# Table build and second round of a token-tower kernel: tiles 8 to 15 projected directly, table stores on SyncE, maxima inside the steps, the second round's outputs on ACT

## The chip, the cores and the metric

The kernel runs on one core of a Trainium2 chip. Its engines are TensorE (PE: matmuls, and transposes through an identity), VectorE (DVE), ScalarE (ACT), GpSimd (POOL) and SyncE (SP, which only issues transfers). Each has its own instruction stream, which it works through in order; semaphores tie them together. ACT and SP each have a queue of transfers, and POOL has one for indirect gathers. The metric is the device time of one execution, in microseconds (us).

## The reference

For 16 sequences of 512 tokens the reference computes, cut to what matters:

```python
h = b + sum(Wt[k][ctx[..., k]] for k in range(4))    # order-4 token table, 1024 wide
x = layernorm(h) @ Win.T + bin                       # 128 wide
for each of 4 layers:
    y = silu(layernorm(x)); x = x + sconv(y) * scl   # complex exponential scan over the sequence
    x = x + W2 @ silu(W1 @ layernorm(x) + b1) + b2   # 512 wide
h = h + layernorm(x) @ Wout.T + bout                 # back to 1024
h = h + layernorm(h) @ (W + sum_e w_e Bf_e A_e).T + bias   # dense 1024 x 1024 with 16 low-rank terms
```

The first weights (1024 x 4100, the token table) are given once; `h` has 8192 rows.

## The kernel before, in words

The 8192 rows are 64 tiles of 128; a round is two sequences, that is 8 tiles (`STEPS`), and there are 8 rounds and a last one that only ends things. Each round has eight steps `k`. A step does the convolution half of one layer for one sequence and the feed-forward half (FFN) of the layer before for the other; from the second round on it also ends one tile of the round before (`tau`): output projection, `end_sum` into `h2`, normalising, the dense product, `out_half` (columns 0 to 511) and, a step later, the late half into `oh`. The tile of step `k` takes `h2[k % 2]`, so `end_sum` (L1274) waits for the transfer of tile `tau - 2` out of it (`s_out`). All five engines' streams are written out in Python, in one fixed order per step.

The token rows of a tile are gathered and added up by POOL (`tokens`, four gathers of 128 rows each, `q` = 0 to 3) into a slot of the ring `G` of 16 slots, which ACT has filled with the bias row before (`fill`). A slot has 1024 columns of sums and 128 columns of the projection to `Win`. The projection is linear, so a projected table can be gathered as well: set-up multiplies the token table by `Win` (in `table_half`, block by block), and the result is written to `ptab` and to `comb_lo` and `comb_hi`, tables in memory that hold a token row and its projection side by side, for the gathers of the later rounds (`whole`). Their token rows are copied there by SP (`copy_rows`, 16 copies of 256 or 257 rows, DRAM to DRAM).

All of this set-up runs inside the first round, next to the eight steps of its layers:

- The table's input comes in eight blocks of 512 columns, each in two halves (`block_in`, SP, 1 MB each), into two buffers `wblk` in the memory of the dense weights `we`. PE makes half products (`table_half(i)`, `i` = 0 to 17, placed by `HALVES`: a list for each step and each of three places in it, where the second, `set_up(1)`, stands before the transpose that gives `c_yT`, and the third, `set_up(2)`, at the step's end). ACT copies each product (`table_block`, placed by `BLOCKS`), PE transposes it, and ACT copies the rows and stores them (`rows_copied`), on its own queue.
- Tiles 0 to 7 are projected directly on PE, by eight transposes and eight products of 128 columns a tile (`direct`), in set-up for tiles 0 to 3 and in step 1 for 4 to 7. Tiles 8 to 15 gather their projection from `ptab` (`projected`, placed by `EARLY_PROJECTED` and `LATE_PROJECTED`), their token rows by `EARLY_TOKENS`.
- The dense weight is the sum of `ffn_wt` and the low-rank product (`lora(i)` on PE, eight column blocks, placed by `LORA`; `lora_sum` and `lora_low` on DVE, `dense_high` on ACT). Its scale needs the largest magnitudes of `lora_a`, `lora_b`, the bias and `ffn_wt`: `largest_lora` stands on DVE at the end of step 4, `largest_dense` and `largest_known` at the end of step 5.

POOL also computes every reciprocal root (`rstd`: `rs_c` for the convolution, `rs_f` for the FFN), in order with its gathers.

Of the kernel before, what the change touches and what calls it, by code (L numbers as in the profile page):

```python
# [33 lines left out]
for _n, _w in (("ln1_w", 4), ("ln1_b", 4), ("phz_re", 4), ("phz_im", 4), ("lc_re", 4), ("lc_im", 4),  # L34
# [26 lines left out]
    [[], []],  # L61
]
EARLY_PROJECTED = [
    [[], []],
    [[], []],
# [6 lines left out]
]  # L72
LATE_PROJECTED = [[(-4, 3)], [(-3, 3), (-2, 3), (-1, 3)]]
STATS = [[-2, -1], [], [], [0], [1], [2], [3], [4, 5]]
STATS_FIRST = [[], [], [], [0, 1], [2, 3], [], [], [4, 5]]
HALVES = {0: ([0, 1], [], [2, 3]), 1: ([4, 5], [], [6, 7]), 2: ([8], [9], [10, 11]), 3: ([12], [13], [14, 15, 16, 17])}
BLOCKS = {2: [4, 5], 3: [6, 7, 8]}
COPY_ORDER = [(q, n) for q in (2, 3, 0, 1) for n in range(4)]
LORA = {5: ([], [0], [1]), 6: ([], [2], [3]), 7: ([4, 5], [6], [7])}
LORA_EARLY = {6: [0, 1], 7: [4, 5]}  # L80
LORA_LATE = {6: [2, 3], 7: [6, 7]}
LORA_ORDER = [1, 2, 3, 4, 5, 6, 7, 0]

def program(nc, idx, tok_wt, tok_w, cols, tok_b, win, bin_, w1t, w2t, woutt, bout, ffn_wt, ffn_bias,
# [10 lines left out]
    with ctx:  # L95
# [6 lines left out]
        def sem(name):  # L102
# [56 lines left out]
        wblk = [[we[:, 4 * b + 2 * n:4 * b + 2 * n + 2, :, :].rearrange("p a b c -> p (a b c)").bitcast(f32).rearrange("p (v j) -> p v j", v=4)  # L159
                 for n in range(2)] for b in range(2)]  # L160
        wtail = sb("wtail", [P, VC, ORDER])
        dg = sb("dg", [P, 4])
        GT = [AR[:, HV * n:HV * n + HV] for n in range(2)]
        ptT = [AR[:, VOCAB + HV * n:VOCAB + HV * n + HV] for n in range(2)]
        pt_rows = [AR[:, 2 * VOCAB + HV * n:2 * VOCAB + HV * n + HV].rearrange("p (t d) -> p t d", t=4) for n in range(2)]
# [7 lines left out]
        tmp_late = [lb[1][:, HV * n:HV * n + HV] for n in range(2)]  # L173
# [20 lines left out]
        def pcol(name, n=0, w=1):  # L194
# [3 lines left out]
        s_par, s_idx, s_rows, s_win, s_w1, s_wo, s_w2, s_weff, s_lora, s_bo = (  # L198
            sem(n) for n in ("par_in", "idx_in", "rows_in", "win_in", "w1_in", "wo_in", "w2_in",
                             "ffnw_in", "lora_in", "bout_in"))  # L200
# [26 lines left out]
        s_dT, s_dc, s_dp = sem("direct_turned"), sem("direct_copied"), sem("direct_product")  # L227
# [23 lines left out]
        class Round:  # L251
# [30 lines left out]
            def early_projected(self, k, part):  # L282
                if self.n == 0:
                    return self.tiles(EARLY_PROJECTED[k][part])
                return self.tiles(LATE_PROJECTED[part]) if self.n == 1 and k == 0 else []

# [29 lines left out]
        def _(sp):  # L316
# [17 lines left out]
            sp.dma_start(wtail[:, :, :], tokv[:, :, 8 * 512:ROWS]).then_inc(s_wt, 16)  # L334
            sp.wait_ge(s_g[STEPS - 1], 16)
# [9 lines left out]
            sp.wait_ge(s_dp, STEPS * 2)  # L345
            sp.wait_ge(s_ptt, 9)
            sp.dma_start(la, lora_a).then_inc(s_lora, 16)
# [5 lines left out]
            sp.wait_ge(s_turns, 2)  # L353
            for q in range(KC):
                sp.dma_start(lb[q], lora_bt[:, q, :]).then_inc(s_lora, 16)
            sp.wait_ge(s_ptp, 16)
            for v in range(0, VC, 2):
                sp.dma_start(weff[:, v:v + 2, :], ffn_wt[:, v:v + 2, :]).then_inc(s_weff, 16)

# [11 lines left out]
            def body(r):  # L371
                for k in range(r.steps()):
                    if r.end_late(k):
# [3 lines left out]
                    if r.end_mm(k):  # L377
# [17 lines left out]
        def _(pool):  # L395
# [22 lines left out]
            def projected(t, q):  # L418
# [8 lines left out]
                after(pool, s_gp[t % STEPS], 64 * (t // STEPS - 1) + 16 * q)  # L427
                gather(G[:, t % RING, VOCAB:WIDE], ptab[0:(q + 1) * (VOCAB + 1), :], idx_sb[:, t, q:q + 1], s_gp[t % STEPS])

            def whole(t, q):  # L430
# [7 lines left out]
                if t < 3 * STEPS:  # L438
                    pool.wait_ge(s_gp[t % STEPS], 64 + 32)
# [30 lines left out]
            def body(r):  # L470
                p = r.p
                for k in range(STEPS):
                    def gathers(part):
# [3 lines left out]
                        for t, q in r.early_projected(k, part):  # L477
                            projected(t, q)
# [55 lines left out]
        def _(act):  # L534
# [13 lines left out]
            for t in range(TPS, RING):  # L548
                fill(t)

            def direct_copied(s):

                for n in range(STEPS * s, STEPS * s + STEPS):
# [8 lines left out]
            def rows_copied(b):  # L562
# [5 lines left out]
                if b < 8:  # L568
                    nc.scalar.activation(pt_rows[b % 2].rearrange("p t d -> p (t d)"), FW[:, HV * (b % 2):HV * (b % 2) + HV], ACT.Copy).then_inc(s_ptr, 1)
                    act.wait_ge(s_ptr, b + 1)  # L570
                    nc.scalar.dma_start(ptab[512 * b:512 * b + 512, :].rearrange("(t p) d -> p t d", p=P), pt_rows[b % 2]).then_inc(s_ptd[b % 2], 16)
                    if b < 4:
# [919 lines left out]
```

## Time and profile before

| | |
|---|---|
| runs | 1834.8 us median of 3 (1834.56 to 1841.73) |
| profiled execution | 1834.54 us, its span 1832.7 us |
| PE, DVE, ACT, POOL busy | 83%, 73%, 28%, 53% of the span |
| largest groups on PE | dense product, three lines of 1024 matmuls, 391.5 us each |
| transfers | 232.86 MB, of which gathers 148.92 MB |

The page gives each engine's busy time over the whole span, and in 40 slices of 45.8 us. The stages differ, so what a change is worth must be read in its own stage, from the timeline of the engine that waits there and from what ended the wait. In the rows below, a timeline row is: start in us, duration in us, engine, line of the kernel, operation, output<-inputs, shape, how often, and in brackets how long the engine was idle before and what ended that. SPq and ACTq rows are issues of transfers.

### The profile page before, as it was taken

How to read it: one execution, taken by the hardware profiler on the slowest of the kernel's cores; microseconds unless marked ns; L12 is line 12 of the kernel's file. 1: busy time of each engine (PE TensorE's matmuls, PEld its weight loads, DVE VectorE, ACT ScalarE, POOL GpSimd, SP SyncE). 2: the span in 40 equal slices, each digit the busy share in tenths (PEclk: the TensorE clock that was granted, in tenths of full speed). 3: DMA queues.
4: the chain of work that ended last, by engine and by line, in shares of the span. 5: the costliest groups of instructions: out<-in, count | busy, mean ns of one | idle time of the engine just before them, and what ended most of it. 6: DMA issues, size and time to landing. Idle time of an engine off the chain costs nothing.

```text
span 1832.7 us, 21134 instructions
## 1 busy us (share of the span) xinstructions
PE 1525.0 (83%) x6867; PEld 784.3 (43%) x6867; DVE 1340.4 (73%) x3224; ACT 519.1 (28%) x704; POOL 966.8 (53%) x989
## 2 busy tenths in 40 slices
PE   3478746754099889998999899989998999899999
PEld 2343313322045444544554455445544554455444
DVE  7555466573088878888888888878888888888553
ACT  4222221222033333333333333333333332222300
POOL 5636665444077756656665666565656665322100
PEclk8798867878599999999999999999999999999999
DMA  9979995335067747775776577657755775000011
GB/s 225 230 227 233 248 291 98 100 106 134 35 128 135 145 88 140 138 147 95 136 146 130 95 148 146 121 105 151 146 114 107 146 145 109 24 29 24 24 46 46
DMA packets 87029, 232.86 MB, mean 127 GB/s; under 512 B 9084, under 2 KB 23684, under 8 KB 86024
## 3 DMA queue, kind: packets, MB, share of 16 engines
q0 software_dynamic: 43776, 148.92, 45.7%
q1 hardware_dynamic: 34664, 78.40, 11.8%
q10 hardware_dynamic: 8480, 4.20, 0.8%
q8 instruction: 55, 0.90, 0.2%
q14 instruction: 54, 0.44, 0.1%
HBM read 193.73 MB, written 54.55 MB: 135 GB/s over the span
## 4 chain that ended last, share of the span: by engine, by line
DVE 29%; PE 22%; DMA 16%; POOL 15%; issue 10%; another core or an unknown queue 4%; ACT 3%; POOLq 0%; DVEq 0%; SPq 0%; ACTq 0%
DVE conv L1300 5%; POOL G L408 5%; DMA G<-comb_hi,idx_hi 4%; PE TF L894 4%; DMA G<-tok_wt,idx_sb 4%; DVE st_e L1132 3%; DVE AR L1274 3%; DMA out<-AR 3%; PE FW L705 3%; POOL rs_c L458 3%; POOL rs_f L458 2%; DVE ezT L1287 2%; ACT ezT L674 2%; PE FO L876 2%
## 5 line engine op out<-in xcount | busy, mean ns | idle before, releaser
L876 PE MATMUL FO<-we,ezT 128*128 128x512 f16 x1024 | 391.6, 382 | 0.0
L877 PE MATMUL FO<-we,ezT 128*128 128x512 f16 x1024 | 391.5, 382 | 0.0
L878 PE MATMUL FO<-we,ezT 128*128 128x512 f16 x1024 | 391.5, 382 | 0.0
L894 PE MATMUL TF<-fg,w 128*128 128x512 f32 x512 | 244.0, 599 | 0.0
L621 ACT ACTIVATE conv<-TC,par 128x512 f32<-128x512 f32 x64 | 49.8, 777 | 489.3 <-PE TC L705 488.5
L408 POOL DMA_INDIRECT G<-comb_lo,idx_sb x80 | 138.1, 1726 | 87.6 <-ACT G L538 36.0
L1300 DVE TENSOR_TENSOR_SCAN conv<-sm,conv 128x512 f32<-128x512 f32 x128 | 171.7, 1382 | 9.5 <-POOL conv L514 9.2
L408 POOL DMA_INDIRECT G<-comb_hi,idx_hi x96 | 158.2, 1648 | 34.8 <-issue 25.9
L669 ACT ACTIVATE fg<-F1a,b1p,sm 128x512 f32<-128x512 f32 x128 | 99.3, 776 | 226.9 <-PE F1a L801 226.5
L408 POOL DMA_INDIRECT G<-tok_wt,idx_sb x80 | 132.4, 1655 | 47.6 <-DMA G<-tok_wt,idx_sb 32.5
L456 POOL TENSOR_TENSOR ve_c<-mv_c,eps_t 128x4 f32<-128x4 f32 x64 | 15.1, 236 | 268.0 <-DVE mv_c L1138 267.7
L878 PEld LDWEIGHTS FO<-we,ezT 128*128 128x128 f16 x1024 | 100.9, 99 | 123.0 <-issue 3.8
L456 POOL TENSOR_TENSOR ve_e<-mv_e,eps_t 128x1 f32<-128x1 f32 x64 | 27.3, 427 | 235.6 <-DVE mv_e L1138 233.1
L1287 DVE SCALAR_TENSOR_TENSOR ezT<-FW,ezT 128x1024 f16<-128x1024 f32 x64 | 78.3, 1223 | 97.3 <-ACT ezT L674 96.9
L705 PE MATMUL TC<-ident,conv 128*128 128x128 f32 x512 | 81.4, 283 | 81.5 <-DVE conv L1143 72.1
L877 PEld LDWEIGHTS FO<-we,ezT 128*128 128x128 f16 x1024 | 101.0, 99 | 103.9 <-issue 3.8
L876 PEld LDWEIGHTS FO<-we,ezT 128*128 128x128 f16 x1024 | 101.1, 99 | 101.5 <-issue 3.5
L1274 DVE SCALAR_TENSOR_TENSOR AR<-FW,sm,G 128x1024 f32<-128x1024 f32 x64 | 82.2, 1284 | 83.3 <-DMA out<-AR 71.3
L894 PEld LDWEIGHTS TF<-fg,w 128*128 128x128 f32 x512 | 98.8, 193 | 81.3 <-issue 63.2
L669 ACT ACTIVATE fg<-F1b,b1p,sm 128x512 f32<-128x512 f32 x128 | 99.0, 773 | 79.0 <-PE F1b L801 79.0
L799 PE MATMUL F1a<-fzh,w1h 128*128 128x512 f16 x128 | 50.7, 396 | 83.3 <-DVE fzl L1197 75.2
L705 PEld LDWEIGHTS TC<-ident,conv 128*128 128x128 f32 x512 | 64.0, 145 | 127.1 <-DVE conv L1143 78.7
(231 smaller groups left out, 2969.8 us busy)
## 6 DMA issues: line engine op xcount, KB each, us to landing
we<-tok_w SPq DMA_DIRECT2D x16, 1024.0 KB, 23.6
out<-AR SPq DMA_DIRECT2D x64, 256.0 KB, 4.3
out<-oh SPq DMA_DIRECT2D x64, 256.0 KB, 3.8
comb_hi<-tok_wt SPq DMA_DIRECT2D x6, 1024.0 KB
comb_lo<-tok_wt SPq DMA_DIRECT2D x6, 1024.0 KB
we<-ffn_wt SPq DMA_DIRECT2D x4, 1024.0 KB, 18.3
comb_hi<-tok_wt SPq DMA_DIRECT2D x2, 1028.0 KB
comb_lo<-tok_wt SPq DMA_DIRECT2D x2, 1028.0 KB
```

What stands on the lines that cost most here:

```text
L408: nc.gpsimd.indirect_dma_start(dst, None, table, bass.IndirectOffsetOnAxis(ap=rows.bitcast(u32), axis=0), compute_op=ALU.add).then_inc(don ...
L458: nc.gpsimd.tensor_tensor(rs[n][:, q], ve[n][:, q], mhalf[:, 0:tiles], ALU.pow).then_inc(rssem, 1)
L669: nc.scalar.activation(fg[:, c, :], F1[c % 2][:, :], ACT.Silu, bias=b1p[:, FC * Lf + c:FC * Lf + c + 1], scale=wds[:, 1:2]).then_inc(f_g, 1)
L705: last = nc.tensor.transpose(dst[:, P * t:P * t + P], src[:, P * t:P * t + P], ident[:, :])
L876: mm(FO[:, o], zh, we[:, v, 0, o], start=v == 0, stop=False)
L877: mm(FO[:, o], zh, we[:, v, 1, o], start=False, stop=False)
L878: last = mm(FO[:, o], zl, we[:, v, 0, o], start=False, stop=v == VC - 1)
L894: return mm(TF[:, :], w2[:, Lf, c, :], fg[:, c, :], start=c == 0, stop=c == FC - 1)
L1132: last = V.bn_stats(st[n][:, t, 6 * q:6 * q + 6], src(t)[:, q * w:q * w + w])
L1274: V.scalar_tensor_tensor(out=h2[k % 2], in0=FW[:, :], scalar=wds[:, 2:3], in1=G[:, tau % RING, 0:VOCAB], op0=ALU.mult, op1=ALU.add).then_i ...
L1287: V.scalar_tensor_tensor(out=ezT[k % 2][:, 1, :], in0=FW[:, :], scalar=ZUP, in1=ezT[k % 2][:, 0, :], op0=ALU.mult, op1=ALU.subtract).then_ ...
L1300: V.tensor_tensor_scan(dst, rb, src, u0[:, L:L + 1], ALU.mult, ALU.add).then_inc(c_scan, 1)
```

## The change

- Tiles 8 to 15 are projected on PE like tiles 0 to 7 (`DIRECT`): 8 and 9 in step 5, 10 and 11 in step 6, 12 to 15 in the second round's first step. ACT copies the result into their slots of `G` (`s_dg`). The 32 gathers from `ptab` for these tiles are gone, and their token gathers come later.
- The table's rows are stored by SP (`rows_out`), between its loads of blocks, and no longer by ACT. Blocks with odd numbers are loaded into ring slots 12 to 15, which are filled only in step 4; so half of the dense weights can be loaded earlier.
- `HALVES`, `BLOCKS` and the `LORA` tables are spread over other places; no half product stands before `c_yT` any more, and the table's end goes to step 4. Lora 6 and 7 end in the second round.
- `largest_lora` is cut in two (`lora_b` and the bias in step 4, `lora_a` in step 5); these and `largest_dense` stand before `ffn_sum`, and `largest_known` in step 6.
- In the second round tiles 0 to 5 are sent out by ACT; SP does so from tile 6 on.

```diff
-HALVES = {0: ([0, 1], [], [2, 3]), 1: ([4, 5], [], [6, 7]), 2: ([8], [9], [10, 11]), 3: ([12], [13], [14, 15, 16, 17])}
-BLOCKS = {2: [4, 5], 3: [6, 7, 8]}
+HALVES = {0: ([], [], [0, 1, 2, 3]), 1: ([4, 5], [], [6, 7]), 2: ([8], [], [9, 10, 11]), 3: ([12], [], [13, 14, 15]), 4: ([16], [], [17])}
+BLOCKS = {1: [2, 3], 2: [4, 5], 3: [6, 7], 4: [8]}
+DIRECT = {(0, 5): [8, 9], (0, 6): [10, 11], (1, 0): [12, 13, 14, 15]}
-LORA = {5: ([], [0], [1]), 6: ([], [2], [3]), 7: ([4, 5], [6], [7])}
-LORA_EARLY = {6: [0, 1], 7: [4, 5]}
-LORA_LATE = {6: [2, 3], 7: [6, 7]}
+LORA = {5: ([], [], [0, 1]), 6: ([], [2], [3, 4]), 7: ([], [5], [6, 7])}
+LORA_EARLY = {(0, 6): [0, 1], (0, 7): [3, 4], (1, 0): [6, 7]}
+LORA_MID = {6: [2], 7: [5]}
...
+            sp.wait_ge(s_lo, 2)
             for b in range(2, 8):
                 block_in(b)
-
-            sp.wait_ge(s_lo, 2)
-            sp.dma_start(bias_row, ffn_bias.partition_broadcast(P)).then_inc(s_bf, 16)
...
+                if b >= 3:
+                    rows_out(b - 3)
+                if b == 3:
+                    sp.dma_start(bias_row, ffn_bias.partition_broadcast(P)).then_inc(s_bf, 16)
+                    sp.dma_start(lb[1], lora_bt[:, 1, :]).then_inc(s_lb, 16)
+                if b == 4:
+                    for v in range(0, VC // 2, 2):
+                        sp.dma_start(weff[:, v:v + 2, :], ffn_wt[:, v:v + 2, :]).then_inc(s_weff, 16)
+            sp.wait_ge(s_turns, 2)
+            sp.dma_start(lb[0], lora_bt[:, 0, :]).then_inc(s_lb, 16)
+            rows_out(5)
+            rows_out(6)
+            sp.wait_ge(s_ptp, 16)
+            for v in range(VC // 2, VC, 2):
+                sp.dma_start(weff[:, v:v + 2, :], ffn_wt[:, v:v + 2, :]).then_inc(s_weff, 16)
+            rows_out(7)
+            rows_out(8)
             sp.wait_ge(s_ptt, 9)
-            sp.dma_start(la, lora_a).then_inc(s_lora, 16)
             for b in range(2):
                 sp.wait_ge(s_ptd[b], 64)
...
+            sp.dma_start(la, lora_a).then_inc(s_lora, 16)
...
+                    if r.n == 1 and k >= 2:
+                        act.wait_ge(e_out, 2 * (tau - 2) + 1)
+                        nc.scalar.dma_start(out[bass.ds((tau - 2) * P, P), 0:HV], h2[k % 2][:, 0:HV]).then_inc(s_out[k % 2], 16)
...
+                    tiles = r.direct(k)
+                    if tiles:
+                        direct_copied(tiles[0], tiles[-1])
+                        act.wait_ge(s_dp, 2 * tiles[-1] + 2)
+                        nc.scalar.activation(G[:, tiles[0]:tiles[-1] + 1, VOCAB:WIDE], TC[:, 0:P * len(tiles)].rearrange("p (t d) -> p t d", d=P), ACT.Copy).then_inc(s_dg, 1)
...
+                    if r.direct(k):
+                        pe.wait_ge(c_h, u + 1)
+                        direct_tiles(r.direct(k))
```

## Rows read from the trace of the kernel before

**Rows 1.** Slices of the page: busy tenths of PE and of the DMA engines.

```profile
PE   3478746754099889998999899989998999899999
DMA  9979995335067747775776577657755775000011
```

**Rows 2.** Windows: stretch, length, busy time by engine, clock, DMA share, GB/s.

```profile
131.00:195.00 64.00, 44.29 (x123) 21.52 (x124) 27.52 (x76) 9.37 (x15) 36.66 (x27) 0.84 0.92 224
195.00:217.00 22.00, 16.05 (x48) 7.33 (x47) 15.16 (x26) 6.34 (x9) 17.52 (x15) 0.92 1.10 292
...
370.00:388.00 18.00, 8.92 (x31) 4.47 (x32) 15.70 (x50) 5.72 (x10) 7.69 (x9) 0.62 0.60 192
...
450.00:460.00 10.00, 0.00 (x0) 0.00 (x0) 0.00 (x0) 0.00 (x0) 0.00 (x0) 0.50 0.06 26
```

**Rows 3.** Timeline of DVE around the hole in the second round.

```profile
423.94 0.74 DVE L1365 SCALAR_TENSOR_TENSOR AR<-FO,sm,AR 128x512 f32<-128x512 f32 x1
...
500.75 1.28 DVE L1274 SCALAR_TENSOR_TENSOR AR<-FW,sm,G 128x1024 f32<-128x1024 f32 x1 [67.27 <-DMA out<-AR]
```

**Rows 4.** Timeline of SP's queue: the copies, then the first output.

```profile
242.12 88.23 SPq L366 DMA_DIRECT2D comb_hi<-tok_wt  x8
330.39 115.92 SPq L364 DMA_DIRECT2D comb_lo<-tok_wt  x8
446.36 39.80 SPq L380 DMA_DIRECT2D out<-AR  x1
```

**Rows 5.** Transfers: issues, KB, median us to landing (last row: 400 to 440).

```profile
AR<-lora_a SPq DMA_DIRECT2D x1, 1024.0 KB, 7.9
...
out<-AR SPq DMA_DIRECT2D x55, 256.0 KB, 4.2
...
G<-tok_wt,idx_sb POOLq DMA_INDIRECT x3, 9.1
```

**Rows 6.** Timeline of DVE: the normalised rows of four steps.

```profile
160.65 1.11 DVE L1143 TENSOR_SCALAR conv<-hA,mv_c,rs_c 128x128 f32<-128x128 f32 x4 [11.45 <-POOL rs_c L458]
...
198.53 1.11 DVE L1143 TENSOR_SCALAR conv<-hB,mv_c,rs_c 128x128 f32<-128x128 f32 x4 [14.99 <-POOL rs_c L458]
...
375.70 1.08 DVE L1143 TENSOR_SCALAR conv<-hA,mv_c,rs_c 128x128 f32<-128x128 f32 x4
...
402.92 1.11 DVE L1143 TENSOR_SCALAR fz<-hA,mv_f,rs_f 128x128 f32<-128x128 f32 x4 [5.21 <-POOL rs_f L458]
```

**Rows 7.** Timeline of ACT: a store it issues, and step 4's `x_conv`.

```profile
218.48 0.38 ACTq L571 DMA_DIRECT2D ptab<-AR  x1
...
232.88 0.78 ACT L621 ACTIVATE conv<-TC,par 128x512 f32<-128x512 f32 x1 [0.87 <-ACT AR L581]
```

**Rows 8.** Timeline of PE: half products, direct products, step 7's turn.

```profile
92.80 6.29 PE L756 MATMUL FO<-we,ezT 128*128 128x512 f32 x8 [6.50 <-DMA we<-tok_w]
...
119.34 2.05 PE L781 MATMUL TC<-ezT,AR 128*128 128x128 f32 x16 [0.25 <-ACT AR L556]
...
128.86 2.05 PE L781 MATMUL TC<-ezT,AR 128*128 128x128 f32 x16 [0.25 <-ACT AR L556]
...
145.81 7.03 PE L756 MATMUL FO<-we,ezT 128*128 128x512 f32 x16
...
331.73 1.12 PE L705 MATMUL TC<-ident,conv 128*128 128x128 f32 x4 [7.66 <-DVE conv L1143]
```

**Rows 9.** Chain that ended last: four of a lora's twelve matmuls.

```profile
278.23 1.72 PE FO L817 x4
```

**Rows 10.** Timeline of DVE: the maxima, and lora sums.

```profile
249.22 1.22 DVE L1334 TENSOR_REDUCE sm<-lz 128x1 f32<-128x1024 f32 x1 [4.45 <-DMA ezT<-lora_bt]
250.48 0.75 DVE L1336 TENSOR_SCALAR AR<-AR,sm 128x1024 f32<-128x1024 f32 x1
...
282.48 9.24 DVE L1349 TENSOR_REDUCE sm<-we 128x1 f32<-128x2048 f32 x4
...
365.84 1.23 DVE L1319 TENSOR_TENSOR FW<-we,FW 128x1024 f32<-128x1024 f32 x1 [3.23 <-PE FW L818]
```

More of the change, by code:

```diff
@@ L172, in program @@
         tmp = [fg[:, 2 * n:2 * n + 2, :].rearrange("p a b -> p (a b)") for n in range(2)]
-        tmp_late = [lb[1][:, HV * n:HV * n + HV] for n in range(2)]
+        tmp_late = [lb[0][:, HV * n:HV * n + HV] for n in range(2)]
         nsel, mix = oh[:, 0:P], oh[:, P:2 * P]
@@ L280, in early_tokens, with direct, lora_early @@
                 return self.tiles(EARLY_TOKENS[k][part]) if self.n == 0 else []
[L282 to L285, printed above, removed]
+            def direct(self, k):
+                return DIRECT.get((self.n, k), [])
+            def lora_early(self, k):
+                return LORA_EARLY.get((self.n, k), [])
             def stats_at(self, k):
@@ L547, in _, with direct_copied @@
             nc.scalar.activation(rad, mag, ACT.Tanh).then_inc(s_rad, 1)
-            for t in range(TPS, RING):
+            for t in range(TPS, RING - TPS):
                 fill(t)
-            def direct_copied(s):
-                for n in range(STEPS * s, STEPS * s + STEPS):
+            act.wait_ge(s_bp, 1)
+            def direct_copied(first, last):
+                for n in range(2 * first, 2 * last + 2):
                     act.wait_ge(s_dT, n + 1)
@@ L634, in body @@
                         x_conv()
[L635 removed]
+                    for i in r.lora_early(k):
                         dense_high(i)
@@ L662, in body @@
                         refill()
+                    if r.n == 1 and k >= 2:
+                        act.wait_ge(e_out, 2 * (tau - 2) + 2)
+                        nc.scalar.dma_start(out[bass.ds((tau - 2) * P, P), HV:VOCAB], oh[:, :]).then_inc(s_out_b, 16)
                     if r.ffn(k):
@@ L681, in body @@
                         nc.scalar.activation(fy[:, :], TF[:, :], ACT.Identity, bias=pcol("b2", Lf)).then_inc(f_y, 1)
+                    tiles = r.direct(k)
[3 more added lines that the diff above has]
+                        nc.scalar.activation(G[:, tiles[0]:tiles[-1] + 1, VOCAB:WIDE], TC[:, 0:P * len(tiles)].rearrange("p (t d) -> p t d", d=P), ACT.Copy).then_inc(s_dg, 1)
                     if r.end(k) and (k == 0 or r.ffn_first(k)):
                         end_high()
+                    if r.first and k == 1:
+                        direct_copied(TPS, STEPS - 1)
+                        x_conv()
+                    for i in r.at(LORA_MID, k):
+                        dense_high(i)
                     for b in r.at(BLOCKS, k):
                         table_block(b)
-                    if r.first and k == 1:
-                        direct_copied(1)
-                        x_conv()
-                        table_block(2)
-                        table_block(3)
-                    for i in r.at(LORA_LATE, k):
-                        dense_high(i)
+                    if r.first and k == 4:
+                        act.wait_ge(s_ptp, 16)
+                        for t in range(RING - TPS, RING):
+                            fill(t)
                     if k < 2:
@@ L769, in direct, with direct_tiles @@
                     pe.wait_ge(c_h, 1)
-                for t in range(TPS):
-                    tile = TPS * s + t
-                    pe.wait_ge(s_g[tile], 64)
+                direct_tiles(range(TPS * s, TPS * s + TPS))
+            def direct_tiles(tiles):
+                for t, tile in enumerate(tiles):
+                    pe.wait_ge(s_g[tile % STEPS], 64 * (tile // STEPS + 1))
                     for half in range(2):
@@ L842, in z_conv @@
                         after(pe, c_h, u)
+                        after(pe, s_dg, len([n for n in DIRECT if n < (r.n, k)]))
                         turn(TC, cz, TPS).then_inc(c_zT, 1)
@@ L1336, in largest_lora, with largest_lora_a @@
                             chain(V.tensor_scalar(lb[q], lb[q], lw[:, q:q + 1], None, ALU.mult))
+                            chain(V.tensor_reduce(wpart[:, q:q + 1], lb[q], AX.X, ALU.max, apply_absolute_value=True))
+                        chain(V.tensor_tensor(dmaxp[:, 2:3], wpart[:, 0:1], wpart[:, 1:2], ALU.max))
+                    def largest_lora_a():
+                        dve.wait_ge(s_lora, 16)
+                        for q in range(KC):
                             chain(V.tensor_scalar(la[:, q, 1:VOCAB], la[:, q, 1:VOCAB], la[:, q, 0:1], None, ALU.subtract))
@@ L1371, in body @@
                     if end and k == 0:
+                        for i in r.lora_early(k):
+                            lora_sum(i)
                         low_halves(True, False)
+                        for i in r.lora_early(k):
+                            lora_low(i)
+                        if r.n == 1:
+                            ones()
                         if layers:
@@ L1405, in body @@
                         if r.first and k == 6:
+                            largest_known(2, dmax)
                             dense_scale()
-                        for i in r.at(LORA_EARLY, k):
+                        for i in r.lora_early(k):
                             lora_sum(i)
@@ L1420, in body @@
                             back()
-                        for t in r.stats_at(k):
+                        for t in r.stats_at(k) if not r.first else []:
                             tile_stats(t)
```

126 lines of the change are left out of this document (58 added, 68 removed), and 19 rows, old and new, of tables (EARLY_PROJECTED, EARLY_TOKENS).

## The prediction

> **What bounds the kernel now.** I read the profile from the whole to the stage. The 40 slices come first: TensorE (PE) is 90% busy from about 500 us to the end, half busy before about 370 us, and at zero around 460 us; the DMA line is at nine tenths for the first 280 us [rows 1]. So three stages have three limits. From about 500 us on PE is the bound, and the change leaves that work alone. The first round, to about 370 us, is a chain of eight steps that wait for table loads, for POOL and for set-up work. Between them, inside the second round, lies a hole.
>
> The windows show the hole: in 450 to 460 no engine works, and DMA moves 26 GB/s at a share of 0.06, one of its sixteen engines [rows 2]. The timeline of VectorE (DVE) names its end: it stood 67.3 us before L1274, for the `out` transfer that must leave `h2` [rows 3]. The DMA queue of SyncE (SP) says why: from 242 to 446 us it issues sixteen copies of table rows, DRAM to DRAM, and `out` of tile 0, ready at 424.7 us [rows 3], is issued behind them [rows 4]. The DVE and POOL rows of the first round then show which wait ends last in each step [rows 6].
>
> The profiled execution took 1834.5 us, 1832.7 of them its span; the median of the runs is 1834.8, so I add to and take from 1834.5.
>
> **The hole (outputs on ACT).** In the second round tiles 0 to 5 leave by the queue of ACT, which no longer has anything else on it. Each step adds two DMA issues to ACT, about 0.4 us each (the nearest: ACT's own table stores) [rows 7]; ACT is 28% busy, and its waits before them (`e_out`) are reached when DVE has just signalled them, so `x_conv`, queued behind the first, does not wait longer. What a transfer on ACT's queue takes beside the copies no row shows. Below: an output of the later rounds lands in 4.2 us [rows 5]. Above: gathers that ran beside the copies, on POOL's queue, landed in 9.1 us [rows 5]; they shared every engine with the copies and were not held up 67 us, and an ACT transfer is nearest to them. DVE wants `h2` back some 8.8 us after `out_half` (424.7 to 433.5, which is the 500.75 of L1274 less its wait [rows 3]). So 67.3 us goes, and I give back 3 us (0 to 10) for a few late landings in the steps that still run beside copies.
>
> **Steps 0 to 3 (halves behind the turn, SP stores, fewer gathers).** In step 0 DVE waited for `c_yT`, which stood behind two table halves; the halves now come behind it. But PE needs the same halves before step 1's FFN, and the second one waits for its load until 92.8 us either way [rows 8]: I take 1.5 us.
>
> Into step 2, DVE waited 11.45 us for POOL, stuck in its gathers; none is left in step 1. Next late are PE's halves of step 1, the last two done at 152.8 [rows 8], less the 1.5: 10 us earlier in all. In step 2 half 9 (3.5 us, half of the two in that row) leaves the path to `c_yT`, but 9, 10 and 11, 10.5 us, now stand before step 3's `z_conv`. Their loads: from about 140 us SP's queue must bring blocks 4 and 5, half the dense weights and two stores, 6.8 MB, beside five gathers of 0.52 MB, 9.4 MB; the stretch 131 to 195 moved 224 GB/s, the one after it 292 [rows 2]; at 260 that is 36 us, to 176, and the last half with its turn ends at 180. Before, POOL held step 3's products until 198.5 with a wait of 14.99 us [rows 6]. Gain so far 19 us (16 to 23 by those two rates).
>
> In step 3 half 13 leaves the path in the same way and 13 to 15 stand behind it. Before, ACT's `x_conv` of step 4 came at 232.88, behind its own table stores [rows 7]; now PE's turn is at about 208 and ACT is through its last block at 210: 23 us. The stores that ACT issued now cost it nothing, but `rows_copied` waits for SP's stores of two blocks ago, which stand in that queue behind a later block's load. PE waits for that same load before, so this is covered if the load is in time; uncovered, a store's 0.5 MB costs 2 us a step at 260 GB/s.
>
> **The maxima (steps 4, 5, 6).** Before, step 4 ended with 4.45 us waiting for `lora_bt` and 9.8 us of reductions and scalings [rows 10]. Now step 4 has the half on `lora_b` and the bias (three reductions of 1.22, two scalings of 0.75: 5.3 us): 23 + 4.45 + 4.5 = 32 us. Step 5 has the other half, 5.5 us, two tiles' statistics, 2.9, and the same 9.2 us over the dense weights [rows 10], all before `ffn_sum`; PE's part of that step has long ended, so they stay on DVE's path. What leaves it is lora 0, twelve f32 matmuls of 128x512 at 0.43 us, 5.2 us [rows 9]. Gain 32 + 5.2 - 5.5 - 2.9 = 29. `lora_a` is issued when all rows are stored, by my sum at 235 to 242, and lands 8 us later [rows 5], about when DVE gets there.
>
> Step 6 pays 1.5 us for `largest_known`, now in front of its scale. Its tail gets two direct tiles, 3.2 us each by the distance of the products of four (119.34 to 128.86) [rows 8], and one lora more, 11.6 us of PE work, where PE stood idle 7.7 us before step 7's turn [rows 8]: 4 us later, and 1 more for `dense_high`, which waits on ACT behind the direct copies. Gain 29 - 1.5 - 5 = 22. Step 7 loses two loras ahead of its FFN, 10.4 us, and at its tail the 3.2 us for which DVE waited for lora 7 [rows 10]: 36 us at the start of the second round, whose `z_conv` was at 375.7 [rows 6].
>
> **Direct tiles in the second round's first step.** Lora 6 and 7 add 6.3 us of sums and low halves to DVE (five passes like that of 1.23 us) [rows 10]. Then four direct tiles, 12.7 us, or about 15 if PE's clock is granted at half, as it was on average 0.62 in 370 to 388 [rows 2], stand between `c_h` and `z_end`; behind `z_end` wait ACT's refill of tile 16, POOL's two gathers for it and only then `rs_f`. Gone are POOL's four projected gathers, which put 5.2 us before `fz` [rows 6]. By links: before, `fz` without that wait would have come at 397.7; take off 36, add 6.3, and it is 368; the direct tiles, 14, and the turn, copy, fill and gathers behind them, 4 more than stands there now, put `fz` at 386 in place of 402.9. So of 36 us 17 are left (5 to 27).
>
> **Sum.** 1834.5 - 17 - 67.3 + 3 = 1753 us.
>
> **Rivals.** First: the hole stays, because the outputs, though on ACT's queue, wait for the copies on the engine that both use. For it speaks that in the hole one engine alone was busy [rows 2]; against it, the gathers' 9.1 us [rows 5]. The copies start at about 240, as before at 242, so `out` would land near 500 again, and all that is gained before is lost in the wait: 1825 to 1837, no change. The Trainium skill, page "DMA: Bandwidth & Descriptors", section "Issuing engines are not separate DMA queues", says that transfers of SP, ACT and POOL run on the same 16 engines, so that several issuers save only the issue time. By that rule the move itself gives nothing, which is this rival; the trace agrees with the interleaving and not with this conclusion, since what held the output was its place in one queue.
>
> Second, on the other side: the same, and the copies start later than before. They stand behind `lora_a`, and that behind every row store. If the blocks of steps 2 to 4 each come at the 224 GB/s of rows 2 and each `rows_copied` waits its 2 us and more, `lora_a` goes out 20 to 30 us late, and `out` lands at 520 to 530: 1855 to 1865. It decides from a start of the copies at about 251 us, 9 us after today's.
>
> Third: the hole goes, but the first round gains nothing, because loads at nine tenths of DMA set its length, not POOL: 1770 to 1785. For it speaks the DMA line [rows 1]; against it, that DVE's two longest waits there name POOL, and that DMA falls to a third from 282 us on.
>
> Fourth: outputs land late, 20 us each, for the three or four steps beside the last copies: 1753 + 40 = about 1790.
>
> **Chances.** The forecast 0.74, the third 0.11, the fourth 0.06, the first 0.06, the second 0.03. The forecast's own range is 1740 to 1768 by its bounds (5 to 27, 0 to 10); to leave out no more than two in ten it takes in the third and a better first round: 1732 to 1786. About half a per cent, 9 us, is what a measurement of this kernel tells from no change. Faster: forecast, third and fourth, 0.91; same: the first, 0.06; slower 0.03.
>
> **What would show it.** L1274 of the second round shows no wait over 10 us, and PE is above eight tenths in the slice around 430 us. The copies begin near 240 us. DVE's L1143 shows no wait of over 5 us for `rs_c` in steps 2 and 3. The second round's first `z_conv` is near 340 us and its second step's `fz` near 386; L1274 of tile 2 near 417. A wait of DVE or ACT for a store of rows in steps 1 to 4, or `out` landing in over 15 us, would make it wrong, as would a new long wait when SP issues its first output behind copies that now share their engine with a working round.

## The result, and the profile after

The changed kernel takes 1767.6 us (median of 4 runs, 1766.3 to 1770.9) against 1835.7 for the kernel before beside it: ratio 0.9625, 95% interval 0.960 to 0.965. The profiled span is 1766.1 us against 1832.7, so 66.6 us shorter. The forecast was 1753, its range 1732 to 1786.

The slices of the changed kernel's page, PE and DMA, 44 us each:

```profile
PE   3478867779986899989998999899989998999999
DMA  9977996347964567747683777377747773000011
```

The zero of PE around 460 us [rows 1] is gone; PE is at eight or nine tenths from about 400 us on, with one dent, the 6 of the slice from 530 to 574 us. That dent is not in the kernel before.

DVE's timeline of the changed kernel, with L1299 the `end_sum` that was L1274:

```profile
332.67 1.08 DVE L1168 TENSOR_SCALAR conv<-hA,mv_c,rs_c 128x128 f32<-128x128 f32 x4
...
368.47 1.23 DVE L1312 SCALAR_TENSOR_TENSOR ezT<-FW,ezT 128x1024 f16<-128x1024 f32 x1 [13.08 <-ACT ezT L684]
374.68 1.12 DVE L1168 TENSOR_SCALAR fz<-hA,mv_f,rs_f 128x128 f32<-128x128 f32 x4 [3.47 <-POOL rs_f L476]
...
384.26 1.28 DVE L1299 SCALAR_TENSOR_TENSOR AR<-FW,sm,G 128x1024 f32<-128x1024 f32 x1
...
405.38 1.28 DVE L1299 SCALAR_TENSOR_TENSOR AR<-FW,sm,G 128x1024 f32<-128x1024 f32 x1
...
515.98 1.11 DVE L1168 TENSOR_SCALAR conv<-hB,mv_c,rs_c 128x128 f32<-128x128 f32 x4 [7.16 <-POOL rs_c L476]
...
548.22 1.12 DVE L1168 TENSOR_SCALAR conv<-hA,mv_c,rs_c 128x128 f32<-128x128 f32 x4 [6.15 <-POOL rs_c L476]
...
570.02 1.28 DVE L1299 SCALAR_TENSOR_TENSOR AR<-FW,sm,G 128x1024 f32<-128x1024 f32 x1 [7.95 <-DMA out<-AR]
```

The kernel before, tile 8's `end_sum`:

```profile
643.09 1.28 DVE L1274 SCALAR_TENSOR_TENSOR AR<-FW,sm,G 128x1024 f32<-128x1024 f32 x1 [0.47 <-PE FW L837]
```

Read the one against the other. The second round begins at 332.67 for 375.70, its second step's `fz` comes at 374.68 for 402.92 [rows 6], so 28.2 us of first-round lead reach it. `end_sum` of tile 2 stands at 405.38 for 500.75 [rows 3], with no wait: a lead of 95.4 us, of which 67.2 are the hole. Tile 6 still leads by 93.2. Then something takes back: three waits around the end of the second round (7.16, 6.15 and 7.95 us, 21.3 together), and tile 8's `end_sum` is at 570.02 for 643.09, a lead of 73.1. From there it wears off slowly, to 66.6 at the end.

SP's queue in the changed kernel says what is still under way there:

```profile
234.00 86.26 SPq L384 DMA_DIRECT2D comb_hi<-tok_wt  x8
320.30 138.83 SPq L382 DMA_DIRECT2D comb_lo<-tok_wt  x8
535.48 17.06 SPq L398 DMA_DIRECT2D out<-AR  x1
552.58 3.31 SPq L394 DMA_DIRECT2D out<-oh  x1
```

The sixteen copies are issued until 459 us, 13 us later than before [rows 4] though they start 8 us earlier, and the first output that SP issues, at 535, takes 17 us only to be issued. A window of 335 to 350 us (columns as in [rows 2]) shows how they run:

```profile
335.00:350.00 15.00, 9.31 (x31) 4.38 (x31) 14.46 (x18) 8.24 (x13) 2.48 (x2) 0.66 0.06 26
```

26 GB/s at a share of 0.06, the numbers of the hole in the kernel before [rows 2]: one DMA engine of sixteen is working.

### The profile page after: what moved, and what is told of

It reads as the page before. It is cut to its first block, busy times and chain, and to the rows that moved or that the text cites. A ratio compares the mean times of both kernels' runs of the same rounds, so it can differ in the third digit from the quotient of the medians.

```text
span 1766.1 us, 21484 instructions
## 1 busy us (share of the span) xinstructions
PE 1550.6 (88%) x7059; PEld 805.8 (46%) x7059; DVE 1342.6 (76%) x3224; ACT 528.6 (30%) x723; POOL 918.8 (52%) x957
## 4 chain that ended last, share of the span: by engine, by line
DVE 28%; PE 22%; DMA 20%; POOL 15%; issue 10%; ACT 4%; SPq 0%; POOLq 0%; DVEq 0%; ACTq 0%
DMA G<-comb_hi,idx_hi 5%; DVE conv L1325 5%; DMA out<-AR 5%; POOL G L426 4%; PE TF L916 4%; DVE st_e L1157 3%; DVE AR L1299 3%; PE FW L722 3%; POOL rs_c L476 3%; DMA G<-tok_wt,idx_sb 2%; POOL rs_f L476 2%; DMA G<-tok_w 2%; DVE ezT L1312 2%; DMA G<-ptab,idx_sb 2%; DMA G<-comb_lo,idx_sb 2%
## 5 line engine op out<-in xcount | busy, mean ns | idle before, releaser
L679 ACT ACTIVATE fg<-F1a,b1p,sm 128x512 f32<-128x512 f32 x128 | 99.5, 777 | 229.0 <-PE F1a L821 228.6
L474 POOL TENSOR_TENSOR ve_e<-mv_e,eps_t 128x1 f32<-128x1 f32 x64 | 31.1, 487 | 185.6 <-DVE mv_e L1163 183.4
L530 POOL TENSOR_TENSOR conv<-conv,cosT 128x512 f32<-128x512 f32 x64 | 93.4, 1459 | 56.0 <-ACT conv L625 56.0
L1299 DVE SCALAR_TENSOR_TENSOR AR<-FW,sm,G 128x1024 f32<-128x1024 f32 x64 | 82.1, 1284 | 25.9 <-DMA out<-AR 12.3
```

Source lines behind the costliest of these rows:

```text
L530: nc.gpsimd.tensor_tensor(cxc, cx, cosT[:, L, :], ALU.mult).then_inc(c_rot, 1)
L679: nc.scalar.activation(fg[:, c, :], F1[c % 2][:, :], ACT.Silu, bias=b1p[:, FC * Lf + c:FC * Lf + c + 1], scale=wds[:, 1:2]).then_inc(f_g, 1)
L1299: V.scalar_tensor_tensor(out=h2[k % 2], in0=FW[:, :], scalar=wds[:, 2:3], in1=G[:, tau % RING, 0:VOCAB], op0=ALU.mult, op1=ALU.add).then_i ...
```

## The experiments

A suspect stood in the code: of the sixteen copies twelve have 256 rows and four have 257. The Trainium skill, page "DMA: Bandwidth & Descriptors", section "Why a DMA increments its semaphore by 16 and not by 1", says that a transfer is spread over the largest number of engines, up to 16, that divides the size of the slowest dimension on both of its sides. By it 256 rows take 16 engines, and 257, a prime, one. The two windows at a share of 0.06 agree; the first four experiments test it.

### 1. The four copies split (changed kernel)

```python
def last_row(q):                       # new
    row = (VOCAB + 1) * q + VOCAB
    table, at = (comb_lo, row) if q < 2 else (comb_hi, row - HALF)
    sp.dma_start(table[at:at + 1, 0:VOCAB], tok_wt[row:row + 1, :]).then_inc(s_cw[q], 16)
for q, n in COPY_ORDER:
    copy_rows(q, n)                    # now 256 rows, whatever n
    if n == 3:
        last_row(q)
```

The waits on `s_cw` go from 64 to 80.

> The changed kernel, with each of the four copies of 257 rows made as 256 rows and 1 row. Theory: a copy of 257 rows runs on one DMA engine, as the window of 450 to 460 us of the kernel before shows (26 GB/s at a share of 0.06), and it is these four that are still on the way at 560 us, in front of SP's first output and of POOL's gathers from the copied table. Split, the last copy lands before 400 us, DVE's waits of 7.16 us for rs_c and of 7.95 us for the output at 520 to 570 us go, tile 8 keeps the lead of about 93 us that tile 6 had (73 now), and the time is near 1747 us (1742 to 1752). Rival 1: the bytes of the sixteen copies beside the gathers cause the loss, whatever engine they use: 1763 to 1770 us, and the waits stay. Rival 2: faster copies on all engines press on the loads and gathers of the first round's last steps: the second round starts later than at 332.7 us, and the time is 1750 to 1762 us.

Measured: 1740.5 us (5 runs, 1738.0 to 1743.2), ratio 0.947 (0.9456 to 0.9485), so 27 us less than the change as made, and a little less than the theory's 1742 to 1752. Three rows of SP's queue, the same window as above, and tile 8's `end_sum`:

```profile
289.89 9.66 SPq L382 DMA_DIRECT2D comb_lo<-tok_wt  x2
299.98 1.60 SPq L389 DMA_DIRECT2D comb_lo<-tok_wt  x1
527.06 0.38 SPq L405 DMA_DIRECT2D out<-AR  x1
```

```profile
335.00:350.00 15.00, 8.47 (x31) 4.24 (x32) 14.53 (x24) 7.96 (x12) 3.30 (x3) 0.66 0.00 0
```

```profile
548.62 1.28 DVE L1306 SCALAR_TENSOR_TENSOR AR<-FW,sm,G 128x1024 f32<-128x1024 f32 x1 [0.67 <-PE FW L865]
```

All copies are issued by 302 us (before 459), the tail of one engine is gone (0 GB/s in 335 to 350), SP's first output is issued in 0.38 us, and tile 8 leads by 643.09 - 548.62 = 94.5 us, where the change as made had 73.1. What the slow copies cost others shows in the transfers of 420 to 540 us, first of the changed kernel, then with the split (queue, count, KB, median us to landing):

```profile
out<-AR ACTq DMA_DIRECT2D x5, 256.0 KB, 6.3
out<-oh ACTq DMA_DIRECT2D x5, 256.0 KB, 8.5
...
out<-AR SPq DMA_DIRECT2D x1, 256.0 KB, 34.5
G<-comb_hi,idx_hi POOLq DMA_INDIRECT x11, 14.0
G<-tok_wt,idx_sb POOLq DMA_INDIRECT x11, 11.4
G<-ptab,idx_sb POOLq DMA_INDIRECT x11, 9.7
```

```profile
out<-oh ACTq DMA_DIRECT2D x5, 256.0 KB, 4.2
...
G<-comb_hi,idx_hi POOLq DMA_INDIRECT x13, 7.0
G<-tok_wt,idx_sb POOLq DMA_INDIRECT x11, 6.4
G<-ptab,idx_sb POOLq DMA_INDIRECT x11, 4.5
```

A gather lands in about half the time when no 257-row copy is under way. Both rivals fall: the waits are gone, and of rival 2 no more is seen than a second round that starts at 334.33 for 332.67.

### 2. The same split in the kernel before

> The kernel before, with the same split of the four copies and nothing else. Theory: the hole came from the four copies on one engine, not from the queue as such; split, all sixteen are issued and landed well before tile 0's output is ready at 424.7 us, DVE's wait of 67.3 us at L1274 goes, though the outputs stay on SP behind the copies, and the time is 1834.8 - 67 = 1767 us (1762 to 1775). Rival: the queue with its sixteen copies holds the output back in any case: 1825 to 1837 us.

Measured: 1766.0 us (4 runs, 1759.4 to 1769.1), ratio 0.9616 (0.9597 to 0.9636). Tile 2's `end_sum`, for the 500.75 with its wait of 67.27 us [rows 3]:

```profile
427.15 1.28 DVE L1281 SCALAR_TENSOR_TENSOR AR<-FW,sm,G 128x1024 f32<-128x1024 f32 x1
```

So the four extra rows alone made the hole: tile 2 is 73.6 us earlier, of which 6.5 were there at the second `fz` (396.42 for 402.92) and 67.1 are the hole. With them copied apart, the old kernel with its old queues is as fast as the whole change.

### 3. Only the outputs on ACT, in the kernel before

In SP's body the two outputs are issued `if ... r.n >= 2` (the first half also at `k == STEPS - 1`), and ACT issues those of the second round, as in the change.

> The kernel before, with only the second round's outputs of tiles 0 to 5 moved from SP's queue to ACT's. Theory: the hole of 67 us goes, and as in the changed kernel some 20 us are lost again where tile 6's output and POOL's gathers wait for copies that now share their engine with a working round: 1834.8 - 67 + 20 = 1788 us (1780 to 1795). Rival 1: the loss of 20 us comes from another part of the change (fewer gathers in the first round, direct tiles): 1765 to 1772 us. Rival 2: outputs on ACT alone are held up beside the copies: above 1800 us.

Measured: 1788.0 us (4 runs, 1782.7 to 1789.6), ratio 0.9721 (0.9702 to 0.974).

```profile
432.76 1.28 DVE L1280 SCALAR_TENSOR_TENSOR AR<-FW,sm,G 128x1024 f32<-128x1024 f32 x1
...
457.57 1.28 DVE L1280 SCALAR_TENSOR_TENSOR AR<-FW,sm,G 128x1024 f32<-128x1024 f32 x1 [2.87 <-DMA out<-AR]
...
580.66 1.11 DVE L1149 TENSOR_SCALAR conv<-hA,mv_c,rs_c 128x128 f32<-128x128 f32 x4 [4.47 <-POOL rs_c L458]
...
594.43 1.28 DVE L1280 SCALAR_TENSOR_TENSOR AR<-FW,sm,G 128x1024 f32<-128x1024 f32 x1
```

The hole is gone here too, and about 20 us come back without any of the first round's edits: tile 8 stands at 594.43, 48.7 us ahead, where tile 2 was 68.0 ahead. The give-back belongs to outputs and gathers beside slow copies. Its waits are not quite those of the changed kernel: tiles 3 to 6 each wait 1.8 to 2.9 us for an output that ACT issued, POOL's `rs_c` costs 4.58 and 4.47, and SP's first output, at 569.61, is issued in 0.35 us.

### 4. The outputs back on SP, in the changed kernel

> The changed kernel, with only the second round's outputs moved back from ACT's queue to SP's. Theory: the hole is back, its end set by the copies, which start 8 us earlier than in the kernel before (234.0 against 242.1 us): the wait at the third end_sum ends near 492 us and the time is 1826 us (1818 to 1832), so that what the first round gains is nearly all lost in the wait. Rival: the earlier start of the copies counts for nothing, or they share less with the first round's gathers: the hole ends at 470 us or before, and the time is 1795 to 1810 us.

Measured: 1823.3 us (4 runs, 1822.1 to 1828.5), ratio 0.992 (0.9905 to 0.9935).

```profile
489.60 1.28 DVE L1293 SCALAR_TENSOR_TENSOR AR<-FW,sm,G 128x1024 f32<-128x1024 f32 x1 [83.16 <-DMA out<-AR]
```

The wait is longer than before (83.2 for 67.3 us) because DVE arrives earlier at a copy that ends when it ends: 11 us of all the first round's lead are left.

### 5. Split copies, outputs back on SP

> The changed kernel with the four copies split as 256 rows and 1 row, and the second round's outputs back on SP's queue. Theory: with the copies landed before the first output is ready, it does not matter which queue issues it; the time stays at that of the split alone, 1740.5 us (1736 to 1745). Rival: the outputs on ACT's queue still save something, since SP waits in order for each tile's two halves: 1748 us or more.

Measured: 1744.2 us (4 runs, 1742.8 to 1746.4), ratio 0.9489 (0.9469 to 0.9508). The split kernel of experiment 1, measured a second time, took 1743.5 us (experiment 11). So differences of 3 us between measurements made at different times say nothing, and the queue that issues the outputs is worth nothing that can be told, once the copies are quick.

### 6. Maxima behind `ffn_sum` again (split copies)

`largest_lora_b`, `largest_lora_a` and `largest_dense` stand behind `ffn_sum()`.

> The changed kernel with the split copies, and the maxima of steps 4 and 5 (largest_lora_b, largest_lora_a, largest_dense) put back behind ffn_sum. Theory of the prediction: they lie on DVE's path in either place, because PE's part of those steps has long ended when DVE gets there; the time stays at 1740.5 us within 3 us, and the second round's first z_conv stays near 334 us. Rival: in front of ffn_sum they fill time in which DVE waits for PE's turn of fy and for ACT; behind it, 5 to 9 us are lost: 1745 to 1750 us.

Measured: 1746.3 us (4 runs, 1740.3 to 1747.2), ratio 0.9501 (0.9482 to 0.9519). The median alone would speak for the rival, by 3 to 6 us; the profile does not: the second round's first `z_conv` is at 332.67 us (334.33 in experiment 1) and its span is 1738.2. So in the profiled execution the place of the maxima made no difference to the first round. But that execution is the fastest of the four (1740.3; the others 1746.2 to 1747.2), so its rows don't show what the others lost: the median stays unexplained, and the rival isn't excluded by it.

### 7. The ended tile in front of the direct tiles (split copies)

```diff
 # PE, second round, k = 0
-                    if r.direct(k):
-                        pe.wait_ge(c_h, u + 1)
-                        direct_tiles(r.direct(k))
                         z_end()
+                        pe.wait_ge(c_h, u + 1)
+                        pe.wait_ge(s_winT, 2)
+                        direct_tiles(r.direct(k), winT_late)   # a copy in ezT[1], since z_end writes ezT[0]
 # ACT: end_high() and refill() in front of direct_copied(...)
```

> The changed kernel with the split copies, and in the second round's first step the turn of the ended tile (z_end), its copy by ACT and the refill put in front of the four direct tiles, which read a copy of winT in ezT[1] that ACT makes in that step (1.2 us). Theory: in the changed kernel DVE waits 13.1 us for ezT behind the direct tiles; with the order reversed this wait falls to about 2 us, POOL's gathers and rs_f come 12 us earlier, and PE, which then has the 14 us of direct tiles in front of the second step's z_ffn turn, sets the gain: that turn comes at 372 us in place of 377.5, and the time is 1735 us (1731 to 1738). Rival: the direct tiles are needed by the second step's normalisation anyway, so that the wait only moves to s_dg: 1738 to 1743 us.

Measured: 1739.1 us (5 runs, 1737.3 to 1740.0), ratio 0.9459 (0.9443 to 0.9475).

```profile
357.22 1.19 DVE L1330 SCALAR_TENSOR_TENSOR ezT<-FW,ezT 128x1024 f16<-128x1024 f32 x1
363.29 1.12 DVE L1186 TENSOR_SCALAR fz<-hA,mv_f,rs_f 128x128 f32<-128x128 f32 x4 [3.37 <-POOL rs_f L484]
371.18 1.14 DVE L1280 SCALAR_TENSOR_TENSOR hB<-G,rs_i,bin_row 128x128 f32<-128x128 f32 x4 [6.78 <-ACT G L710]
...
378.97 1.28 DVE L1317 SCALAR_TENSOR_TENSOR AR<-FW,sm,G 128x1024 f32<-128x1024 f32 x1
```

The wait of 13.08 us is gone and `fz` is 13 us earlier (376.30 in experiment 1), `end_sum` of tile 1 only 6.9 (385.87). PE's turn of `fz` behind the direct tiles is at 371.35, where the theory had it (372). But half of the wait has moved where the rival said: L710 is ACT's copy of the direct tiles (`s_dg`), and DVE now stands 6.78 us before it (no such wait in experiment 1). So each is half right in that step. By tile 7 the lead is 4.3 us, and the time lies in the rival's range, 4 us above the theory's. Against experiment 1, measured at another time, a difference of 1.4 us can't be told.

### 8. Table halves in the old order (split copies)

`HALVES = {0: ([0, 1], [], [2, 3]), 1: ([4, 5], [], [6, 7]), 2: ([8], [9], [10, 11]), 3: ([12], [13], [14, 15]), ...}`

> The changed kernel with the split copies, and the table halves of steps 0, 2 and 3 back where they stood: halves 0 and 1, 9 and 13 in front of the turn of cy. Theory of the prediction: in step 0 DVE waits again for that turn, and the first step's z_conv comes 1.5 us later than with the halves behind it (138.2 for 136.7 us); 3.5 us of half 9 come back in front of step 2's turn, and later waits swallow most of it: 1740 to 1745 us. Rival, from the changed kernel's trace, where the halves behind the turn wait 5.3 us for their loads: PE uses its idle time better in the old order, z_conv of the first step is at 135 us, and the time is the same or up to 3 us less: 1737 to 1741 us.

Measured: 1740.6 us (4 runs, 1738.8 to 1742.4), ratio 0.949 (0.9469 to 0.9512). In the total nothing can be told. In the rows the rival holds: step 1's `z_conv` is at 134.19 us (136.75 in experiment 1), and tile 1's `end_sum` at 382.14 (385.87). The reason stands in PE's rows, first with the new order (the changed kernel), then with the old:

```profile
92.63 3.70 PE L773 MATMUL FO<-we,ezT 128*128 128x512 f32 x8 [1.59 <-DMA we<-tok_w]
99.25 5.40 PE L773 MATMUL FO<-G,ezT 128*128 128x512 f32 x8 [2.92 <-DMA G<-tok_w]
105.41 3.70 PE L773 MATMUL FO<-G,ezT 128*128 128x512 f32 x8 [0.76 <-DMA G<-tok_w]
111.70 0.38 PE L819 MATMUL F1a<-fzh,w1h 128*128 128x512 f16 x1 [1.71 <-issue]
```

```profile
93.17 5.93 PE L780 MATMUL FO<-we,ezT 128*128 128x512 f32 x8 [6.95 <-DMA we<-tok_w]
...
109.52 0.38 PE L826 MATMUL F1a<-fzh,w1h 128*128 128x512 f16 x1 [1.46 <-DMA w<-w2t]
```

All four halves behind the turn leave no time between them for their loads; the FFN of step 1 begins 2.2 us later. PE keeps this lead: in step 4 its FFN is 3.3 us ahead of experiment 1 (209.00 for 212.29), though `z_conv` of steps 3 and 4, with halves 9 and 13 in front of the turn again, is not.

### 9. POOL's projected gathers left out (kernel before, split copies)

`early_projected` issues nothing, and the waits on `s_gp` for tiles 8 to 15 are gone.

> The kernel before with the split copies, and without the 32 gathers of projected rows for tiles 8 to 15 and the waits for them; these tiles lack the projected part in this run, and no direct tiles take its place. It prices POOL's gathers alone. Theory: the two waits of 11.45 and 14.99 us for POOL in steps 2 and 3 and the 5.21 us in front of fz go, the next latest work is PE's table halves with their loads, and of 31 us some 20 are left: 1766 - 20 = 1746 us (1740 to 1752). Rival, the third of the prediction: loads at nine tenths of DMA set the length of these steps, and the gathers cost little: 1758 to 1767 us.

Measured: 1765.3 us (4 runs, 1760.7 to 1768.4), ratio 0.9603 (0.9578 to 0.9627): as without the edit (1766.0), and in the rival's range. The theory fell, and the rows show how, DVE's and one of PE's:

```profile
160.94 1.11 DVE L1148 TENSOR_SCALAR conv<-hA,mv_c,rs_c 128x128 f32<-128x128 f32 x4 [11.56 <-POOL rs_c L465]
184.01 1.11 DVE L1148 TENSOR_SCALAR conv<-hB,mv_c,rs_c 128x128 f32<-128x128 f32 x4 [0.19 <-POOL rs_c L465]
188.69 6.25 PE L761 MATMUL FO<-we,ezT 128*128 128x512 f32 x8 [4.95 <-DMA we<-tok_w]
201.54 0.69 DVE L1202 SCALAR_TENSOR_TENSOR fzl<-TF,fzh 128x512 f16<-128x512 f32 x1 [12.47 <-ACT fzh L637]
217.31 1.11 DVE L1148 TENSOR_SCALAR conv<-hA,mv_c,rs_c 128x128 f32<-128x128 f32 x4 [0.17 <-POOL rs_c L465]
...
244.40 1.22 DVE L1337 TENSOR_REDUCE sm<-lz 128x1 f32<-128x1024 f32 x1 [3.56 <-DMA ezT<-lora_bt]
...
256.97 1.11 DVE L1148 TENSOR_SCALAR conv<-hB,mv_c,rs_c 128x128 f32<-128x128 f32 x4 [0.17 <-POOL rs_c L465]
```

Step 2's wait stays: it comes from the token gathers, which the change moved to later steps and this run did not. Step 3 is 14.7 us earlier (198.68 in experiment 2, 198.53 before [rows 6]), but step 4 only 4.4 (217.31 for 221.72): in step 3 a half of PE's, in front of its turn, waits for its load until 188.69, so that the turn comes at 195.21 for 199.84, and DVE stands 12.47 us for what ACT makes of it. That is the rival's mechanism, and it takes 10.3 of the 14.7 us. By step 5 the rest is lost too, 256.97 against 257.01 in experiment 2: in step 4 DVE stands before the load of `lora_bt`, which SP issues behind the row stores, at 234.07 us (236.98 in experiment 2, where DVE came late enough not to wait). That made a new theory: the lead that the change has in steps 2 to 4 only counts because it loads `lora_b` early as well.

### 10. `lora_b` loaded late (changed kernel, split copies)

```diff
-                    sp.dma_start(lb[1], lora_bt[:, 1, :]).then_inc(s_lb, 16)      # b == 3
-            sp.dma_start(lb[0], lora_bt[:, 0, :]).then_inc(s_lb, 16)              # after s_turns
+            for q in range(KC):
+                sp.dma_start(lb[q], lora_bt[:, q, :]).then_inc(s_lb, 16)
             sp.dma_start(la, lora_a).then_inc(s_lora, 16)
```

> The changed kernel with the split copies, and with both loads of lora_b put back behind all row stores, just in front of lora_a. Theory, formed after the run without projected gathers, where 14.7 us gained at step 3 were gone at step 5's z_conv (257.0 us in both) behind a wait for lora_bt: the lead of steps 2 to 4 only lasts if lora_b is there in step 4. Late, DVE stands at largest_lora_b from 220 to about 246 us, step 5's z_conv comes at about 255 in place of 229 us, and the time is 1763 us (1755 to 1770), as of the kernel before with split copies. Rival: the lead comes from POOL's gathers and the stores moved off ACT, and lora_b's place in the queue is worth its own wait of 4.45 us at most: 1740 to 1748 us.

Measured: 1762.9 us (4 runs, 1761.9 to 1763.4), ratio 0.9608 (0.9586 to 0.9629).

```profile
241.77 1.22 DVE L1366 TENSOR_REDUCE sm<-lz 128x1 f32<-128x1024 f32 x1 [20.69 <-DMA ezT<-lora_bt]
...
250.81 1.10 DVE L1175 TENSOR_SCALAR conv<-hB,mv_c,rs_c 128x128 f32<-128x128 f32 x4
```

A wait of 20.69 us, step 5 at 250.8 for 229.0, and 22 us on the total. Two loads in their old place in the queue cost 22 of the 25.5 us by which experiment 1 is ahead of experiment 2, that is of what all the other edits gain beside the split. At the second round's first `z_conv` 14.6 us are still left (354.61 for 369.19 in experiment 2); that step's direct tiles take them, and `fz` is at 396.70 for 396.42.

### 11. The three edits together, and the split alone again

Split copies, the ended tile first (7) and the old order of halves (8).

> The changed kernel with the split copies, the ended tile's turn in front of the direct tiles, and the table halves of steps 0, 2 and 3 in the old order. Theory: the leads by rows add up, about 4 us of the reversed order at tile 7 and 3.5 us of the halves, 7.5 us in front of the split alone: 1733 us (1730 to 1737). Rival: later waits of the second and third round take them back, as they took most of the first of the two: 1737 to 1741 us.

> The changed kernel with the split copies alone, once more, beside the kernel of the three edits on the same chip. Theory: 1740.5 us (1737 to 1743), as in its first run; the distance to the other is then free of the chip. Rival: the two runs of this kernel differ by more than 4 us, and differences of that size between the experiments say nothing.

Measured beside each other: 1736.4 us (5 runs, 1730.6 to 1740.5), ratio 0.9455 (0.9438 to 0.9472), and 1743.5 us for the split alone (5 runs, 1742.1 to 1746.6), ratio 0.9487 (0.9471 to 0.9503). The two edits are worth some 7 us together, as the theory said, though the intervals of the two ratios just touch; the profiled spans are 1728.4 and 1739.5, and tile 7's `end_sum` stands at 502.86 against 512.00. This is the fastest version that was run, 31 us under the change as made.

## Why the prediction was right, and where not

The time fell in the range, and its two large terms were of the right kind. That it fell there is in part luck: the first round gave 11.2 us more than its term, the late landings took 19.3 more, and 6.5 went where nothing was expected; these errors cancel in part. The stated range was also widened for the third rival; the forecast's own, 1740 to 1768, holds 1767.6 only at its edge (by its bounds of 5 and 10 us its upper end is 1772). The sum, in leads over the kernel before, each from its `end_sum` or `fz`:

| term | predicted | measured | from |
|---|---|---|---|
| first round, to the second round's second `fz` | 17 | 28.2 | 402.92 - 374.68 |
| hole | 67.3 | 67.2 | 95.4 at tile 2, less 28.2 |
| late landings beside copies | -3 | -22.3 | 73.1 at tile 8, less 95.4 |
| third round to the end | 0 | -6.5 | 66.6 in the span, less 73.1 |
| sum | 81.3 | 66.6 | spans |

**The hole.** Right in size, and right that a place in a queue held the output: with the 257-row copies in place, the queue decides between 1767.6 and 1823.3 us (experiment 4). But I did not ask why one engine of sixteen was busy; I read that share as a reason for the first rival, not as the cause. It is the cause: experiment 2 removes the hole with the queue left as it was. The rule of the first rival (several issuers save only issue time; page "DMA: Bandwidth & Descriptors" of the Trainium skill, section "Issuing engines are not separate DMA queues") therefore fits where the queue ahead is quick (experiment 5) and misses 56 us where something slow stands ahead.

**The 3 us for late landings** is the term that failed: 22.3. What it priced, ACT's outputs in steps beside the copies, was sized right: they landed in 6.3 and 8.5 us, inside my 4.2 to 9.1, and from tile 2 to tile 6 the lead falls by 2.2 us. The other 20 go at tiles 7 and 8, in waits that the term left out: 7.16 and 6.15 us for POOL's `rs_c`, whose gathers take twice as long to land (experiment 1), and 7.95 for SP's first output, which took 34.5 us to land. I had read the copies at 400 to 440 us, where most of the round waited. The four copies need 4 x 1.05 MB at 26 GB/s, an estimate of some 160 us of one engine; with the round at work they end later, and SP's first output, at 535 us, still meets them. The text named that output as a sign of being wrong. The fourth rival, outputs 20 us late, was nearest to it; it had 40 us and a chance of 0.06 (its 20 us in three or four steps make 60 to 80, not 40). Experiment 3 loses about as much, 19.3 us, without the first round's edits, by partly other waits.

**The first round** gained more. The steps so far as the rows give them, predicted and measured: step 1 +1.5 and -1.5; step 2's turn 10 and 7.0 (9.6 at DVE's row before it); step 3's turn 19 and 16.2; step 4's `x_conv` 23 and 24.5; step 5 32 and 34.7; step 6 29 and 34.9; step 7's turn 22 and 27.1; the second round 36 and 43.0; its `fz` 17 and 28.2.

- Step 1 had the wrong sign: I took the halves behind the turn as a gain and did not see that they would wait for their loads there (experiment 8).
- From step 5 to step 6 I took 3 us off the lead; none went. I charged step 6 with `largest_known` and forgot to take it out of step 5, where it stood for 2.0 us; and the half on `lora_a` took 4.2 us (244.78 to 248.98 in the changed kernel), not 5.5. These rows of the kernel before are the waits of `largest_known`:

```profile
292.38 0.28 DVE L1048 TENSOR_REDUCE dg<-F1a 3x1 f32<-3x128 f32 x1 [0.47 <-PE F1a L787]
...
293.59 0.16 DVE L1051 COPY sm<-F1b 128x3 f32<-128x3 f32 x1 [0.68 <-PE F1b L792]
```

- The direct tiles of the second round cost 43.0 - 28.2 = 14.8 us, not 19. The mechanism was the one named (they stand between `c_h` and `z_end`): experiment 7 turns the order round, and the wait of 13.08 us goes, though 6.78 come back at `s_dg`.

**The third rival**, loads and not POOL, was given 0.11 and lost on the time, but experiments 9 and 10 give it part of the argument: without POOL's projected gathers alone the total stays as it was, since 10.3 of 14.7 us go behind a half that waits for its load and the rest behind `lora_bt`; and the place of two loads in SP's queue is worth 22 us. My sum added the gathers' gain and the 4.45 us wait for `lora_bt` as separate terms. They are not: with the load late, that wait grows by whatever the steps before gain.

Open: the 6.5 us that go between tile 8 and the end. They go in losses of up to 2 us, mostly near round starts; with split copies 3 us go in the same way (94.5 at tile 8, 91.5 at the last tile), and no run separates them. The median of experiment 6, some 6 us over its profiled execution, is open too.

## What to carry to other kernels

When a window shows DMA at one sixteenth, look at the shapes of what is in flight before moving anything: a row count such as 257 may be the whole stall, and a few lines may do the work of a rebuilt schedule. A wait that is short today is not the price of its cause: it grows by whatever is gained ahead of it, so a lead has to be followed through the next load that does not move with it. And a transfer that "runs beside" others has to be priced in the kernel as it will be, with the engines busy that were idle in the trace.

## What the runs showed of the hardware

Not expected: a DRAM-to-DRAM copy of 257 rows of 4 KB moves at 26 GB/s at a DMA share of 0.06, one engine of sixteen, while copies of 256 rows, with POOL's gathers beside them, brought DMA to this in 240 to 320 us of experiment 1 (16.7 of its 24.1 MB are SP's):

```profile
240.00:320.00 80.00, 64.30 (x248) 35.06 (x247) 57.19 (x107) 21.74 (x31) 33.46 (x33) 0.91 1.04 301
```

And while such copies are under way, transfers of other queues are slower too: gathers issued by POOL landed in 9.7 to 14.0 us beside it and in 4.5 to 7.0 without, and an output issued from SP took 17.06 us to leave the queue, where 0.38 was enough after the split. That they wait for the very engine that the copy holds is my reading; no view shows the engines one by one.
